# Graph GRU kernel: order of the work at the end of the last step changed, with separate gate buffers and two output banks

**Profile.** One profiled execution on the slowest core, in us unless ns is written; L12 is line 12 of the kernel. 1 busy time (PEld: TensorE's weight loads), 2 busy tenths in 40 slices (PEclk: granted clock), 3 DMA queues, 4 the chain that ended last, 5 costly groups with the idle time before them and its releaser, 6 DMA issues.

```text
span 655.1 us, 8335 instructions
## 1 busy us (share of the span) xinstructions
PE 603.5 (92%) x3378; PEld 314.0 (48%) x3378; DVE 305.7 (47%) x488; ACT 221.5 (34%) x409; POOL 29.3 (4%) x36
## 2 busy tenths in 40 slices
PE   2278989998899999999999999999999999999994
PEld 1155555655554444444554444454444455444453
DVE  6979999999935730222250222241222223122224
ACT  0597966666645421111130111131111122111111
POOL 2482000000000000000000000000000000000000
PEclk9999999999999999999999999999999999999996
DMA  5159797778860120000041000031000023300001
GB/s 133 39 114 188 134 164 120 146 145 151 137 117 16 34 52 1 0 1 0 1 81 21 0 0 0 0 64 36 0 0 0 0 57 50 92 1 16 17 16 54
DMA packets 124157, 36.01 MB, mean 55 GB/s; under 512 B 115707, under 2 KB 122906, under 8 KB 124124
## 3 DMA queue, kind: packets, MB, share of 16 engines
q1 hardware_dynamic: 123404, 33.94, 27.4%
q0 software_dynamic: 720, 1.61, 0.9%
HBM read 5.28 MB, written 1.60 MB: 10 GB/s over the span
## 4 chain that ended last, share of the span: by engine, by line
PE 70%; DVE 20%; ACT 5%; issue 2%; DMA 1%; SPq 1%; ACTq 0%; DVEq 0%
PE ps L1083 40%; DVE adj L602 16%; PE ps L1046 4%; PE ps L1053 4%; PE ps L1049 4%; PE ps L1047 4%; PE ps L1050 4%; PE ps L1052 4%; PE ps L966 4%; ACT adj L790 1%; DMA adj<-in_x_dram 1%; PE ps L998 1%; PE ps L958 1%; DVE work L602 1%; ACT msgs L809 1%
## 5 line engine op out<-in xcount | busy, mean ns | idle before, releaser
L1083 PE MATMUL ps<-adj,msgs 126*128 126x504 f16 (+2 forms) x1400 | 270.2, 352 | 0.0
L1083 PEld LDWEIGHTS ps<-adj,msgs 126*128 126x128 f16 (+1 forms) x1400 | 127.0, 98 | 143.9 <-issue 12.8
L644 DVE SCALAR_TENSOR_TENSOR work<-ps,cols,work 128x504 f32<-128x504 f32 (+1 forms) x35 | 23.9, 682 | 285.8 <-ACT work L848 284.8
L602 DVE TENSOR_TENSOR adj<-work,adj 128x3072 f16<-128x3072 f16 (+1 forms) x129 | 138.5, 1144 | 5.3 <-PE ps L958 5.3
L858 ACT ACTIVATE work<-ps,cols 128x504 f32<-128x504 f32 (+1 forms) x28 | 17.7, 633 | 281.9 <-PE ps L1053 250.8
L958 PE MATMUL ps<-adj 128*128 128x150 f16 x972 | 80.8, 222 | 20.6 <-DVE adj L602 15.3
L958 PEld LDWEIGHTS ps<-adj 128*128 128x128 f16 x972 | 63.5, 99 | 63.3 <-DVE adj L602 27.0
L998 PE MATMUL ps<-adj,msgs 126*128 126x504 f16 x288 | 83.9, 375 | 0.0
L809 ACT ACTIVATE msgs<-ps 128x450 f16<-128x450 f32 x132 | 71.7, 550 | 32.8 <-PE ps L958 31.1
L650 DVE TENSOR_TENSOR work<-hT,work 128x504 f32<-128x504 f32 (+1 forms) x35 | 21.8, 624 | 29.1 <-ACT work L852 29.1
L966 PE MATMUL ps<-hT,WmT 128*128 128x504 f32 (+1 forms) x70 | 32.8, 550 | 0.0
(11 more groups left out here) (122 smaller groups left out, 378.4 us busy)
## 6 DMA issues: line engine op xcount, KB each, us to landing
msgs<-in_x_dram SPq DMA_DIRECT2D x1, 1512.0 KB
out_dram<-msgs SPq DMA_DIRECT2D x6, 252.0 KB
msgs<-msgs SPq DMA_TRANSPOSE x28, 3.2
adj<-msgs SPq DMA_TRANSPOSE x19, 6.2
adj<-in_L_gnn_W_ih_dram SPq DMA_DIRECT2D x1, 192.0 KB, 3.0
adj<-in_L_gnn_W_hh_dram SPq DMA_DIRECT2D x1, 192.0 KB, 3.2
adj<-in_dst_dram,adj POOLq DMA_INDIRECT x10, 3.1
msgs<-adj SPq DMA_TRANSPOSE x7, 3.6
```

Source lines behind the costliest of these rows:

```text
L602: ins = nc.vector.tensor_tensor(slot[q][:, at:at + rows * width].rearrange("p (t j d) -> p t j d", t=rows, d=2), key.broadcast_to(shape), ...
L1083: last = nc.tensor.matmul(bank[:, 0:w], msgs[0:ROWS[k], mpart(0, k, part):mpart(0, k, part) + H], adj[0:ROWS[k], k * RS + TW * j:k * RS + ...
```

**Timings so far.**

| | before |
|---|---|
| median of 3 runs | 656.48 us |
| lowest and highest | 654.93 and 657.81 us |
| the profiled execution, its own time | 656.9 us |
| its span in the trace | 655.1 us |
| TensorE busy | 603.5 us (92%) |
| VectorE busy | 305.7 us (47%) |
| ScalarE busy | 221.5 us (34%) |
| last matmul of the kernel's last aggregation ends | 641.79 us |
| last VectorE operation ends | 651.10 us |

**Reference program.**

```python
def step(h, _):
    messages = h[col] @ W_msg.T + b_msg
    agg = segment_sum(messages, row, num_segments=num_nodes)
    gi = agg @ W_ih.T + b_ih
    gh = h @ W_hh.T + b_hh
    i_r, i_z, i_n = split(gi, 3, axis=-1)
    h_r, h_z, h_n = split(gh, 3, axis=-1)
    r = sigmoid(i_r + h_r)
    z = sigmoid(i_z + h_z)
    n = tanh(i_n + r * h_n)
    return (1.0 - z) * n + z * h, None

h = maximum(layernorm(x), 0.0)
h, _ = scan(step, h, None, length=5)
return x + h
```

**Modification.** On TensorE the short tile's gate products now come before tile 5's output transposes, which in turn no longer wait for the input to be added to tile 4; tile 5's transposes go to PSUM bank 7 instead of 6. On VectorE the last two tiles' operations are interleaved: tile 4's input is added between tile 5's tanh argument and its tanh, the short tile's tanh argument comes ahead of tile 5's last operation, and the two remaining additions of the input come at the very end. ScalarE and VectorE keep the short tile's gates in buffers of their own, cut out of the unused columns of `aggT`.

```diff
+        ends = [aggT[:, 101 * i:101 * (i + 1)] for i in range(1, 4)]
+        out_bank = [6, 6, 6, 6, 6, 7, 6]
...
-            def gates(g, cols, w):
+            def tanh_arg(g, w, r=rS, t=tS):
                 v.wait_ge(r_ready, past(g + 1))
                 v.wait_ge(n_summed, g + 1)
                 v.wait_ge(n_ready, past(g))
...
+            def gates(g, cols, w):
+                tanh_arg(g, w)
+                old_minus_new(g, cols, w)
+                times_z(g, w)
+                next_h(g, cols, w)
...
-                    for j in range(NT):
+                    for j in range(NT - 2 if last else NT):
                         gates(g0 + j, TW * j, WIDTH[j])
                         if last:
-                            if 1 <= j < NT - 1:
+                            if j >= 1:
                                 add_x(j - 1)
-                            if j == NT - 2:
-                                add_x(j)
...
-                    if last:
-                        add_x(NT - 1)
+                def end_of_last_step():
+                    g, a, w = STEPS * NT - 2, TW * (NT - 2), WIDTH[NT - 2]
+                    b, u = TW * (NT - 1), WIDTH[NT - 1]
+                    r, z, n = ends
+                    tanh_arg(g, w)
+                    add_x(NT - 3)
+                    old_minus_new(g, a, w)
+                    times_z(g, w)
+                    tanh_arg(g + 1, u, r, r)
+                    next_h(g, a, w)
+                    old_minus_new(g + 1, b, u, r, n)
+                    times_z(g + 1, u, r, z)
+                    next_h(g + 1, b, u, r, n)
+                    add_x(NT - 2)
+                    add_x(NT - 1)
...
-                                            psM[0:rows, 0:n * H].rearrange("p (k f) -> p k f", f=H),
+                                            ps[0:rows, out_bank[j], 0:n * H].rearrange("p (k f) -> p k f", f=H),
...
+            def gates_of_end(g, w):
+                r, z, n = ends
+                act.wait_ge(r_summed, g + 1)
+                nc.scalar.activation(r[:, 0:w], psR[:, 0:w], ACT.Sigmoid, bias=brz[:, 0:1]).then_inc(r_ready, 1)
+                act.wait_ge(z_summed, past(g + 1))
+                nc.scalar.activation(z[:, 0:w], psZ[:, 0:w], ACT.Sigmoid, bias=brz[:, 1:2]).then_inc(z_ready, 1)
+                act.wait_ge(n_arg, past(g + 1))
+                nc.scalar.activation(n[:, 0:w], r[:, 0:w], ACT.Tanh, bias=bcol[:, 2:3]).then_inc(n_ready, 1)
...
-                        gates(g0 + j, WIDTH[j])
+                        if last and j == NT - 1:
+                            gates_of_end(g0 + j, WIDTH[j])
+                        else:
+                            gates(g0 + j, WIDTH[j])
...
-            def out_transpose(j):
+            def out_transpose(j, bank=6):
...
                 aggregate(NT - 1, 12, NCH)
+                gru(STEPS * NT - 1, NT - 1)
                 pe.wait_ge(h_ready, past(STEPS * NT - 1))
+                out_transpose(NT - 2, out_bank[NT - 2])
+                pe.wait_ge(h_ready, past(STEPS * NT))
                 pe.wait_ge(out_added, NT - 2)
-                out_transpose(NT - 2)
-                gru(STEPS * NT - 1, NT - 1)
-                pe.wait_ge(h_ready, past(STEPS * NT))
-                pe.wait_ge(out_added, NT - 1)
                 out_transpose(NT - 1)
```

More of the change, by code:

```diff
@@ L212, in gnn_gated_recurrent_kernel @@
         agg0.append(aggT[:, 0:WIDTH[EARLY]])
+        ends = [aggT[:, 101 * i:101 * (i + 1)] for i in range(1, 4)]
+        out_bank = [6, 6, 6, 6, 6, 7, 6]
+        assert WIDTH[NT - 1] <= 101 and 4 * 101 <= TW
         init_bank = [6] * NT
@@ L643, in gates, with old_minus_new, times_z, next_h @@
                 v.wait_ge(n_ready, past(g))
-                nc.vector.scalar_tensor_tensor(out=tS[:, 0:w], in0=psH[:, 0:w], scalar=bcol[:, 5:6], in1=rS[:, 0:w],
+                nc.vector.scalar_tensor_tensor(out=t[:, 0:w], in0=psH[:, 0:w], scalar=bcol[:, 5:6], in1=r[:, 0:w],
                                                op0=ALU.add, op1=ALU.mult).then_inc(gated, 1)
                 v.wait_ge(gated, g + 1)
-                nc.vector.tensor_tensor(tS[:, 0:w], psI[:, 0:w], tS[:, 0:w], ALU.add).then_inc(n_arg, 1)
+                nc.vector.tensor_tensor(t[:, 0:w], psI[:, 0:w], t[:, 0:w], ALU.add).then_inc(n_arg, 1)
+            def old_minus_new(g, cols, w, r=rS, n=nS):
                 v.wait_ge(n_ready, past(g + 1))
-                h = hT[:, cols:cols + w]
-                nc.vector.tensor_tensor(rS[:, 0:w], h, nS[:, 0:w], ALU.subtract).then_inc(h_minus_n, 1)
+                nc.vector.tensor_tensor(r[:, 0:w], hT[:, cols:cols + w], n[:, 0:w], ALU.subtract).then_inc(h_minus_n, 1)
+            def times_z(g, w, r=rS, z=zS):
                 v.wait_ge(h_minus_n, g + 1)
                 v.wait_ge(z_ready, past(g + 1))
-                nc.vector.tensor_tensor(rS[:, 0:w], rS[:, 0:w], zS[:, 0:w], ALU.mult).then_inc(z_times, 1)
+                nc.vector.tensor_tensor(r[:, 0:w], r[:, 0:w], z[:, 0:w], ALU.mult).then_inc(z_times, 1)
+            def next_h(g, cols, w, r=rS, n=nS):
                 v.wait_ge(z_times, g + 1)
-                nc.vector.tensor_tensor(h, rS[:, 0:w], nS[:, 0:w], ALU.add).then_inc(h_ready, 1)
+                nc.vector.tensor_tensor(hT[:, cols:cols + w], r[:, 0:w], n[:, 0:w], ALU.add).then_inc(h_ready, 1)
+            def gates(g, cols, w):
[3 more added lines that the diff above has]
+                next_h(g, cols, w)
             with v.If(fast):
@@ L697, in _ @@
                 step(STEPS - 1, True)
+                end_of_last_step()
             with v.Else():
@@ L1053, in gru_products @@
                 nc.tensor.matmul(psZ[:, 0:w], WihT[:, 1, :], src_agg, start=False, stop=True).then_inc(z_summed, 1)
-            def out_transpose(j):
+            def out_transpose(j, bank=6):
                 for k in CHUNKS[j]:
-                    last = nc.tensor.transpose(psM[0:ROWS[k], (k % TQ) * H:(k % TQ + 1) * H],
+                    last = nc.tensor.transpose(ps[0:ROWS[k], bank, (k % TQ) * H:(k % TQ + 1) * H],
                                                hT[:, KC * k:KC * k + ROWS[k]], ident[:, :])
```

**Predicted.** Behind 641.8 us only the serial chain of the last two tiles was taken to set the end; VectorE ends 3.9 us earlier, the store leaves 3 to 3.9, 3.4 was taken: 653.1 us, range 651.5 to 655.3.

**Effect.** Change in run time: -0.24%.

| | before | after |
|---|---|---|
| median of 20 runs | 656.93 us (654.93 to 657.81) | 655.12 us (654.66 to 655.59) |
| ratio | | 0.9976 (95%: 0.9969 to 0.9983) |
| profiled span | 655.1 us | 653.3 us |
| eviction of the short tile's aggregate starts | 642.04 us | 642.44 us |
| VectorE's last operation ends | 651.10 us | 646.89 us |

A forecast was written before the change was run, and what follows sets the result against it.

The forecast's parts named there:

- The compute chain: Last two tiles, from the short tile's eviction: VectorE's last addition ends at about 647.15 us, 3.9 us earlier than before.
- The store: At the end: queued behind tile 5's, it starts near 649 not 648 us, gain about 3 us; both at once, 3.9.

**Why the prediction got the chain right and the end wrong.**

The prediction was 653.1 us, 3.4 us less than before; the kernel takes 655.12 us, 1.8 us less than the 656.93 us of 20 runs before (ratio 0.9976, 0.9969 to 0.9983). The direction was right and the gain about half of what was forecast.

- **The main cause of the outcome.** The reordering shortens the compute chain from the short tile's eviction to the last addition from 9.06 to 4.45 us, and the short tile's store gives 2.4 us of it back: the time from VectorE's last operation to the end of the span grew from 4.0 to 6.4 us. With tile 5's store left out, that time was 4.0 us again and the kernel took 652.98 us.
- **The compute chain: right in its order, and by luck that close in its time.** The forecast was that VectorE ends 3.9 us earlier, at about 647.15 us; it ends at 646.89, 4.2 us earlier. Two misses cancel in this. The profiled execution was 0.4 us later already at 249 us, so that tile 5's state came at 645.26 instead of the forecast 644.95. And tile 5's transposes were put at half clock, 1.09 us, but ran at full clock, with 0.69 us to the addition's start. Counted from the short tile's eviction the chain gained 4.6 us and not 3.9.
- **The store: the step that failed.** It was said that the short store, if it queues behind tile 5's, starts near 649 instead of 648 us and costs 0.9 us, and half of that was taken. Instead it reached its steady rate only at about 650.2 us and cost 2.4 us. The row that was read, 193 GB/s in 648 to 649 us, told how long tile 5's store runs when it is alone. It did not tell that the short store goes through a single DMA engine, nor that it gets hardly anything through until the last of tile 5's data has moved, at about 649.6 us. As an estimate from the traces, some 1.2 us of the 2.4 are the wait for a store of the 1.4 us that tile 5's took before, and the 0.9 us, had they been taken whole, came near this; some 0.6 us are the longer run of that store, and some 0.6 us pass between its end and the steady rate. The last two the prediction put at nothing.
- **What shows the single engine.** The short store moves 22 GB/s at a DMA share of 0.07, about 1 of 16, for some 2.3 us, before and after the change. Stored as 96 and 5 rows by the same queue, the same bytes no longer show such a stretch, the tail fell from 6.4 to 3.85 us, and the kernel took 652.53 us. The Trainium skill, page DMA: Bandwidth & Descriptors, section "Why a DMA increments its semaphore by 16 and not by 1", says that a transfer is split over the largest number of engines up to 16 that divides the slowest dimension of both its sides: 1 for 101 rows, 16 for 96. The trace agrees, with a share of 0.07 for 101 rows, and with the packets under 512 B: 1 where only the short store ran at the end, 15 with tile 5's store of 126 rows ahead of it, 35 with that store and the split one, which fits 1, 14 and 16 + 5 engines.
- **Not chiefly the queue.** Issued from ScalarE's queue instead of SyncE's, the short store got 8 and 26 packets through in the two microseconds beside tile 5's store, against 42 in one when alone; the tail was 5.8 us, so 0.6 of the 2.4 us came back, with three loads of code beside the stores there and two in the changed kernel. The Trainium skill, page DMA: Bandwidth & Descriptors, section "Issuing engines are not separate DMA queues", says that transfers of all issuing engines run on the same 16 DMA engines and interleave. The trace agrees as far as these 1.8 us that stayed.
- **The end of compute is no longer what counts.** With tile 5's addition moved ahead of the short tile's last operations, VectorE ended 2.2 us later and the kernel took 654.63 us (653.47 to 655.17), not more than the 655.12 us of the change. Of the 4.6 us gained on the chain, 2.2 us were thus worth nothing as long as the short store was one transfer of 101 rows. Part of this is that tile 5's store took 1.4 us there and 2.0 us in the changed kernel.
- **What stays open.** Why tile 5's store took about 2.0 instead of 1.4 us is not shown. The short store right behind it is one candidate. The trace has another: two loads of code, of 16 and 8 KB, ran for 1.36 and 0.75 us beside its first half, until about 648.45 us, and from 648.75 us on only some 43 to 45 GB/s moved, twice the 22 of one engine, up to about 649.6 us. That fits two engines which the loads had held. In the two kernels in which the store took 1.4 us, no load ran beside it until its last quarter microsecond. No run took the loads away. They do not make the tail alone: with the rows split, two loads ran there as well, and all data had moved by 649.9 us. Open too is why, behind tile 5's last data, almost nothing moved for some 0.6 us. The load of code in 650 to 651 us (0.02 MB) is not the reason: it starts at about 650.6 us, when the short store has its steady rate, and the rate stays.

**What to carry to other kernels.**

When a change brings two stores closer together at the end of a kernel, price the last store by the engines it runs on, and not by its bytes: a DMA share of 0.07 over a few microseconds was a transfer on one engine here, and what ran ahead of it on that engine delayed all of it. The tail grew by 2.4 us. A row count with a large divisor up to 16, 96 of the 101, and the rest as a small transfer of its own, was worth 2.6 us here, more than the whole reordering. Once the last compute ends before the store ahead of the last one is through, look at the stores first: 2.2 us more of compute cost nothing here.

**What the hardware showed beyond the expected.**

50.5 KB in one transfer of 101 rows took some 2.3 us at 22 GB/s, while tile 5's 252 KB went in about 1.4 us, before the change and with tile 5's addition moved ahead. In the changed kernel tile 5's data took about 2.0 us, with the short store issued about 0.4 us behind it and two loads of code beside it. The queues of the kind "instruction", which load code, in 647 to 648 us (packets, MB, share of 16 engines; 8.5% of 1 us are 1.36 us of one engine):

```profile
q8 instruction: 1, 0.02, 8.5%
q14 instruction: 1, 0.01, 4.7%
```

What was left of tile 5's store in 649.0 to 649.5 us, first before the change and then after it:

```profile
649.00:649.50 0.50, 0.00 (x0) 0.00 (x0) 0.18 (x1) 0.29 (x2) 0.00 (x0) 0.50 0.02 6
```

```profile
649.00:649.50 0.50, 0.00 (x0) 0.00 (x0) 0.00 (x0) 0.00 (x0) 0.00 (x0) 0.50 0.18 44
```

And the transposes of tile 5 found TensorE at full clock (1.00 in 645 to 646 us) where it had 0.50 before; the short tile's products, from 642.8 to 644.4 us, now lie between the aggregation and them, where TensorE stood still before.
